# Neighbour maximum: first half of the rows turned, compared, summed and given its statistics inside the loop as an extra group; output stored in two halves

**Profile.** How to read it: one execution, slowest core, us unless ns; L and a number is a source line. 1 busy time by engine, 2 the same in 40 slices (tenths; PEclk the granted TensorE clock), 3 DMA queues, 4 the chain that set the end, 5 groups by cost and what they waited for, 6 DMA issues and landing times.

```text
span 2572.5 us, 23698 instructions
## 1 busy us (share of the span) xinstructions
PE 2394.8 (93%) x7824; PEld 1138.0 (44%) x7889; DVE 1957.8 (76%) x3390; ACT 1000.0 (39%) x1094; POOL 305.3 (12%) x397
## 2 busy tenths in 40 slices
PE   8999999999999999989999996599979999999993
PEld 5444444444444444534444443443435444333442
DVE  5787686767676677579999997776767753899987
ACT  5575765655655555640000003888861011000001
POOL 3000000000000000000000000000000005775240
PEclk9999999999999999899999997899989999999997
DMA  9989898989899888624343422066765787544521
GB/s 360 353 304 347 304 350 307 355 311 336 326 335 345 336 320 337 238 99 156 139 163 131 162 100 115 34 252 272 290 247 216 307 311 255 151 125 129 148 64 33
DMA packets 117075, 608.67 MB, mean 237 GB/s; under 512 B 11040, under 2 KB 15936, under 8 KB 62304
## 3 DMA queue, kind: packets, MB, share of 16 engines
q1 hardware_dynamic: 92016, 513.89, 54.0%
q0 software_dynamic: 19040, 51.31, 6.4%
q10 hardware_dynamic: 5904, 42.01, 4.0%
HBM read 522.95 MB, written 84.21 MB: 236 GB/s over the span
## 4 chain that ended last, share of the span: by engine, by line
PE 66%; DVE 13%; ACT 11%; issue 6%; DMA 2%; POOL 1%; ACTq 0%; SPq 0%; DVEq 0%; POOLq 0%
PE PS L762 29%; PE PS L904 17%; PE PS L998 9%; PE PS L975 5%; DVE OT L2007 4%; PE PS L743 2%; ACT R L1344 2%; DVE R L1884 2%; DVE R L1891 1%; PE PS L733 1%; ACT R L1366 1%; DVE st L1607 1%; POOL V L676 1%; DVE R L1508 1%; DVE R L1518 1%
## 5 line engine op out<-in xcount | busy, mean ns | idle before, releaser
L762 PE MATMUL PS<-A,V 128*128 128x512 f32 x1024 | 490.4, 602 | 1.7
L762 PE MATMUL PS<-A,R 128*128 128x512 f32 x1024 | 490.0, 601 | 1.8 <-issue 0.2
L904 PE MATMUL PS<-R 128*128 128x512 f32 x1024 | 441.1, 592 | 0.0
L975 PE MATMUL PS<-A,R 128*128 128x512 fp8e4 x1536 | 340.2, 382 | 22.4 <-DVE OT L2007 20.8
L1774 DVE SCALAR_TENSOR_TENSOR R<-R,Mt 128x1024 f32<-128x1024 f32 x256 | 322.8, 1280 | 18.1 <-PE PS L904 17.5
L2007 DVE TENSOR_TENSOR OT<-OT,PS 128x2048 f32<-128x2048 f32 x126 | 287.9, 2285 | 33.2 <-PE PS L975 31.0
L904 PEld LDWEIGHTS PS<-R 128*128 128x128 f32 x1024 | 194.3, 190 | 240.2 <-issue 237.8
L1039 ACT ACTIVATE R<-PS,cols 128x512 bf16<-128x512 f32 x256 | 173.2, 677 | 327.1 <-PE PS L733 278.6
L1500 DVE TENSOR_SCALAR R<-R 128x512 bf16<-128x512 bf16 x256 | 74.2, 292 | 279.5 <-ACT R L1039 279.1
L762 PEld LDWEIGHTS PS<-A,R 128*128 128x128 f32 x1024 | 185.6, 191 | 168.9 <-issue 165.6
L762 PEld LDWEIGHTS PS<-A,V 128*128 128x128 f32 x1024 | 185.5, 191 | 168.5 <-issue 165.2
(11 more groups left out here) (262 smaller groups left out, 2659.1 us busy)
## 6 DMA issues: line engine op xcount, KB each, us to landing
A<-in_adjT SPq DMA_DIRECT2D x200, 2048.0 KB, 8.7
onehot_d<-R POOLq DMA_DIRECT2D x128, 256.0 KB, 7.0
A<-s_d SPq DMA_DIRECT2D x16, 2048.0 KB, 14.3
A<-onehot_d SPq DMA_DIRECT2D x32, 1024.0 KB, 6.8
s_d<-R ACTq DMA_DIRECT2D x16, 1024.0 KB, 6.9
s_d<-OT ACTq DMA_DIRECT2D x16, 1024.0 KB, 7.5
s_d<-X ACTq DMA_DIRECT2D x8, 1024.0 KB, 9.9
A<-in_adjT SPq DMA_DIRECT2D x8, 1024.0 KB, 5.2
```

Of the source, the lines that this page charges most:

```text
L762: ins = pe.matmul(bank(k), v[:, blk(h, it, b ^ swapped(p)) + jj, :], A[b][:, jj * HALF + k * BANK:jj * HALF + (k + 1) * BANK], start=it == ...
L904: last = pe.matmul(agg_bank(q, k, e), Y[:, k, s, :], QA[:, n % 4, e * BANK:(e + 1) * BANK], start=s == 0, stop=s == NT - 1)
L975: last = pe.matmul(bank(4 * (g % 2) + i), OP[:, e, j, :], hot[:, k, j % HOTS, i * BANK:(i + 1) * BANK], start=e == 0, stop=e == 2)
```

**Starting point.**

| what | value |
|---|---|
| median of 3 runs | 2566.54 us (2565.52 to 2573.94) |
| profiled execution, its own time | 2574.12 us |
| its span | 2572.5 us |
| PE / DVE / ACT / POOL busy | 93% / 76% / 39% / 12% |
| 2440 to 2500 us: PE / DVE busy | 60.00 / 52.92 of 60 us, granted clock 1.00 |
| L2021, joining `V` and the turned tiles, x8 | 2530.62 to 2536.21 us, 0.69 us each |
| L2026 to L2028, the flag's small operations | 2540.70 to 2541.27 us |
| L679 on GpSimd to L2031, then to the next VectorE operation | 2541.46 to 2541.87, then to 2542.95 us |
| L2069, `X + V`, 128x4096 | 4.43 us |
| L1612 to L1615, from variance to scale | 2555.97 to 2557.06 us |
| DMA share from 2540 to 2573 us | 0.23 of 33 us |

**Reference program.**

```python
def _graph_pool(out, adj):                     # out: 4096 x 128, adj: 4096 x 4096, about 0.8% set, plus the diagonal
    masked = jnp.where(adj_blk[:, :, None] != 0, out[None, :, :], neg)
    return jnp.max(masked, axis=1)             # for each row block

h = input @ weight
out = jnp.maximum(adj @ h + bias, 0.0)
pooled = _graph_pool(out, adj)
x = _layernorm(x + pooled, axis=-1)            # (x - m) / sqrt(v + eps); the kernel's output, 4096 x 128 float32
```

**Change tried.** Ahead of group 116, TensorE turns the 16 finished tiles of the first half as an extra group in the same bank rotation; VectorE joins them to `V` there, and puts the first half's row maximum after group 117, its sum with `X` after group 119, its bn_stats after groups 120 to 123 and its bn_aggr after group 125. After the loop the same is done for the second half alone, with its sum and statistics ahead of the wait for the flag. The slow branch makes sum and statistics of all rows anew. The result is normalised in `V` instead of `X`, and stored in two halves, each as soon as both engines have normalised it.

```diff
+EARLY = 116
+        def turn_of(g):
+            return g + 1 if g >= EARLY else g
             def finish(n):
-                sp.wait_ge(x_ready, n)
-                sp.dma_start(out.rearrange("(t p) c -> p t c", p=P), X[:, :, :]).then_inc(out_st, 16)
-                sp.wait_ge(out_st, 16)
+                out_v = out.rearrange("(t p) c -> p t c", p=P)
+                for h in range(2):
+                    sp.wait_ge(ln_dve, 4 * (n - 1) + 2 * h + 2)
+                    sp.wait_ge(ln_act, 4 * (n - 1) + 2 * h + 2)
+                    sp.dma_start(out_v[:, 16 * h:16 * h + 16, :], V[:, 16 * h:16 * h + 16, :]).then_inc(out_st, 16)
+                sp.wait_ge(out_st, 32)
...
             for g in range(1, 2 * NT * SLOTS):
+                if g == EARLY:
+                    pe.wait_ge(px_free, EARLY - 1)
+                    for t in range(NT // 2):
+                        last = pe.transpose(bank(4 * (EARLY % 2) + t // 4)[:, t % 4 * P:(t % 4 + 1) * P],
+                                            OT[:, t * P:(t + 1) * P], ident[:, :])
+                    last.then_inc(px_full, 1)
                 group(g)
             pe.wait_ge(x_ready, 4)
-            transposes(lambda t: OT[:, t * P:(t + 1) * P])
+            for g in range(4, 8):
...
-            normalise(5, X, X)
+            normalise(5, V, V)
...
+                if g == EARLY:
+                    first = V[:, 0:16, :].rearrange("p t c -> p (t c)")
+                    dve.wait_ge(px_full, EARLY + 1)
+                    dve.wait_ge(best_in, 16 * NT)
+                    dve.tensor_tensor(first, first, PS[:, 4 * (EARLY % 2) * BANK:(4 * (EARLY % 2) + 4) * BANK], ALU.max)\
+                        .then_inc(px_free, 1)
...
+                if g == EARLY + 1:
+                    row_max(0)
+                if g == EARLY + 3:
+                    add_x(0)
+                if g in range(EARLY + 4, EARLY + 8):
+                    v_stats(g - EARLY - 4)
+                if g == EARLY + 9:
+                    v_spread(0)
...
-            for g in range(8):
-                dve.wait_ge(ms_full, n_m + g + 1)
+            for g in range(4, 8):
+                dve.wait_ge(ms_full, n_m + g - 3)
...
-            after(did(dve.tensor_reduce(rowm, V[:, :, :], AX.X, ALU.max)))
+            row_max(1)
...
             dve.sem_inc(bad_made, 1)
+            add_x(1)
+            for g in range(4, 8):
+                v_stats(g)
+            v_spread(1)
             dve.wait_ge(bad_all, 1)
...
-            after(did(dve.tensor_tensor(X[:, :, :], X[:, :, :], V[:, :, :], ALU.add)))
-            normalise(X, X)
-            dve.sem_inc(x_ready, 1)
```

More of the change, by code:

```diff
@@ L234, in program @@
         dnv = sem("dnv")
+        again = sem("again")
         block = ctx.enter_context(nc.Block())
@@ L967, in group @@
                     pe.wait_ge(a_in[b], 16 * (USES_POOL + A_L1[b]) + 16 * SLOTS * (c // NBUF + 1))
-                if g > 1:
-                    pe.wait_ge(px_free, g - 1)
+                n = turn_of(g)
+                if n > 1:
+                    pe.wait_ge(px_free, n - 1)
                 if g == NT // 2 * SLOTS:
@@ L974, in group @@
                     for i in range(4):
-                        last = pe.matmul(bank(4 * (g % 2) + i), OP[:, e, j, :],
+                        last = pe.matmul(bank(4 * (n % 2) + i), OP[:, e, j, :],
                                          hot[:, k, j % HOTS, i * BANK:(i + 1) * BANK], start=e == 0, stop=e == 2)
@@ L1016, in _ @@
             for g in range(1, 2 * NT * SLOTS):
+                if g == EARLY:
[4 more added lines that the diff above has]
+                    last.then_inc(px_full, 1)
                 group(g)
             pe.wait_ge(x_ready, 4)
-            transposes(lambda t: OT[:, t * P:(t + 1) * P])
+            for g in range(4, 8):
+                m = misc()
+                for k in range(4):
+                    t = 4 * g + k
+                    last = pe.transpose(m[:, k * P:(k + 1) * P], OT[:, t * P:(t + 1) * P], ident[:, :])
+                last.then_inc(ms_full, 1)
         @block.scalar
@@ L1995, in greatest, with row_max, add_x, v_stats @@
                                   AX.X, ALU.max).then_inc(g_used, 1)
+            def row_max(h):
+                did(dve.tensor_reduce(rowm[:, 16 * h:16 * h + 16], V[:, 16 * h:16 * h + 16, :], AX.X, ALU.max))
+            def add_x(h):
+                after(own.n)
+                did(dve.tensor_tensor(V[:, 16 * h:16 * h + 16, :], V[:, 16 * h:16 * h + 16, :],
+                                      X[:, 16 * h:16 * h + 16, :], ALU.add))
+            def v_stats(g):
+                after(own.n)
+                for t in range(4 * g, 4 * g + 4):
+                    did(dve.bn_stats(st6[:, 0, t, :], V[:, t, :]))
+            def v_spread(h):
+                after(own.n)
+                for t in range(16 * h, 16 * h + 16):
+                    did(dve.bn_aggr(mv[:, 0, t, :], st6[:, 0, t, :]))
             for g in range(2 * NT * SLOTS):
@@ L1999, in _ @@
                 half = OT[:, h * HALF:(h + 1) * HALF]
-                src = PS[:, 4 * (g % 2) * BANK:(4 * (g % 2) + 4) * BANK]
-                dve.wait_ge(px_full, g + 1)
+                if g == EARLY:
[4 more added lines that the diff above has]
+                        .then_inc(px_free, 1)
+                n = turn_of(g)
+                src = PS[:, 4 * (n % 2) * BANK:(4 * (n % 2) + 4) * BANK]
+                dve.wait_ge(px_full, n + 1)
                 if g % (NT * SLOTS) == 0:
@@ L2005, in _ @@
                 else:
-                    dve.wait_ge(px_free, g)
+                    dve.wait_ge(px_free, n)
                     dve.tensor_tensor(half, half, src, ALU.max).then_inc(px_free, 1)
+                if g == EARLY + 1:
[6 more added lines that the diff above has]
+                    v_spread(0)
                 if g == parts_at:
@@ L2013, in _ @@
                     greatest(t)
-            dve.wait_ge(px_free, 2 * NT * SLOTS)
-            dve.wait_ge(best_in, 16 * NT)
+            dve.wait_ge(px_free, 2 * NT * SLOTS + 1)
             dve.sem_inc(x_ready, 1)
             n_m = 137
-            for g in range(8):
-                dve.wait_ge(ms_full, n_m + g + 1)
+            for g in range(4, 8):
+                dve.wait_ge(ms_full, n_m + g - 3)
                 m = bank(4 + (n_m + g) % 4).rearrange("p (t c) -> p t c", c=P)
@@ L2022, in _ @@
                     .then_inc(ms_free, 1)
-            dve.wait_ge(ms_free, n_m + 8)
-            after(did(dve.tensor_reduce(rowm, V[:, :, :], AX.X, ALU.max)))
+            dve.wait_ge(ms_free, n_m + 4)
+            row_max(1)
+            after(own.n)
             after(did(dve.tensor_reduce(bad[:, 3:4], rowm, AX.X, ALU.min)))
@@ L2066, in _ @@
                     dve.wait_ge(dn, t1 + 4)
-            with dve.Else():
-                pass
-            after(did(dve.tensor_tensor(X[:, :, :], X[:, :, :], V[:, :, :], ALU.add)))
-            normalise(X, X)
-            dve.sem_inc(x_ready, 1)
+                dve.tensor_tensor(V[:, :, :], V[:, :, :], X[:, :, :], ALU.add).then_inc(again, 1)
+                dve.wait_ge(again, 1)
+                for t in range(NT):
+                    dve.bn_stats(st6[:, 0, t, :], V[:, t, :]).then_inc(again, 1)
+                dve.wait_ge(again, NT + 1)
+                for t in range(NT):
+                    dve.bn_aggr(mv[:, 0, t, :], st6[:, 0, t, :]).then_inc(again, 1)
+                dve.wait_ge(again, 2 * NT + 1)
+            with dve.Else():
+                after(own.n)
+            lns.n += 1
+            dve.tensor_scalar(rstd[:, 0, :], mv[:, 0, :, 1], EPS, None, ALU.add).then_inc(ln_var, 1)
+            dve.wait_ge(ln_std, lns.n)
+            after(did(dve.reciprocal(rstd[:, 0, :], rstd[:, 0, :])))
+            dve.scalar_tensor_tensor(out=st6[:, 0, :, 0], in0=mv[:, 0, :, 0], scalar=-1.0,
+                                     in1=rstd[:, 0, :], op0=ALU.mult, op1=ALU.mult).then_inc(ln_mean, 1)
+            for g in range(0, 8, 2):
+                for t in range(4 * g, 4 * g + 4):
+                    ins = dve.tensor_scalar(V[:, t, :], V[:, t, :], mv[:, 0, t, 0:1], rstd[:, 0, t:t + 1],
+                                            ALU.subtract, ALU.mult)
+                ins.then_inc(ln_dve, 1)
 _INS = ["x", "xT", "adj", "adjT", "W1", "f1", "W2", "f2", "ff0", "ff0T", "ff1T", "attc", "g1", "b1", "g2", "b2",
```

**Effect.** New time over old: 0.9963, so close to no change.

The changed kernel took 2561.1 us (median of 8 runs, 2557.57 to 2564.97) against 2571.84 us for the kernel before (median of 8 runs, 2565.52 to 2574.68, the three given above among them). The ratio is 0.9963 with a 95% interval of 0.9951 to 0.9976. The profiled execution had a span of 2563.3 us.

What follows compares the result with a forecast made beforehand. TensorE was taken to bound the loop near its end, with a mostly VectorE chain behind it. 14.7 us saved behind the loop less 8.7 paid in it gave 6.0 us net, to 2560.5 us; range 2555.5 to 2566.

Steps and rivals of the forecast that it cites:

- the 14.7 us of the chain: Behind the loop: 11.7 us of halved work and vanished wait leave the chain, plus 3 us from the split store.
- VectorE would become the bound in the last twelve groups: End of the loop: VectorE replaces TensorE as bound, so most of the moved VectorE work is paid again there.
- The moved row maximum, sum and statistics: In the loop on VectorE: 2.2 + 2.2 + 3.1 + 1.1 = 8.6 us, against eleven gaps of 0.30, 3.3 us.
- The loop's price: Loop's end: 2.7 + 8.6 - 3.3 = 8.0 us later, with 0.7 added for gaps, 8.7 us.
- gaps between the added operations: In the loop on VectorE: some 0.05 us between added operations, 0.7 us in all.
- The transposes: In the loop on TensorE: 16 added transposes cost 2.7 us, by 5.37 for 32.
- The joins: Behind the loop: half of the eight joins leave the chain, about 2.5 us of 5.6.
- The wait for GpSimd's reduction: Behind the loop: the 0.6 us wait is gained, as the second half's work covers it.
- bn_stats was to save 3.1 us: Behind the loop: half of bn_stats leaves the chain, 3.1 of 6.28 us.
- The store's 3 us: End of the kernel: the first half is sent while ScalarE makes the second, saving 3 us.
- The rival: Loop's end: stalled TensorE gets half clock, four groups take 5.2 us, not 2.59; about 2571 us; chance of slower 0.05.
- The reason given for doubting it: On TensorE near the loop's end: half clock is doubted, as the clock is 1.00 where it runs and stalls are short.

**Why the prediction was right, and where its steps missed.**

The main cause of the outcome: the chain behind the loop became 14.6 us shorter, because half of its VectorE work left it and half of the store left early, and the loop became 7.7 us longer, because VectorE has little idle time in it. That is 6.9 us net, 0.27%, by the traces. Of these, 3.0 us come from the store cut in two and 2.9 from the first half's row maximum, sum and statistics (8.05 us less behind the loop, with the flag's part, and 5.15 more inside). The last 1.0 us is that of the transposes and joins (3.59 less behind, 2.56 more inside), and it is no more than what a higher granted clock gave them.

The forecast was 14.7 less 8.7, 6.0 us, 0.23%. Two timings gave 0.37%, outside the 0.3% within which the forecast put the gain with a chance of 0.65, and 0.20%, inside it. That the time itself came within 0.6 us of the forecast, 2561.1 against 2560.5, is luck: the forecast stood on a median of three runs, 2566.54 us, which later medians of the same kernel (2570 to 2572 us) put some 5 us too low, and the gain between the medians, 10.7 us, was 4.7 more than forecast. Only 0.9 us of that lies in the changed part; the second timing of the changed kernel gave 2564.6 us.

That the 14.7 us of the chain were met is in part luck too: the joins saved 1.1 us more than forecast, by the clock, and the flag and bn_stats saved 0.6 and 0.4 less. With the clock's share of about 1.2 us taken off, the net gain would be some 5.7 us, an estimate from the joins' point below.

Point by point:

- That VectorE would become the bound in the last twelve groups and the work moved there would mostly be paid again: so it was. With only the transposes and the join left in the loop, the loop grew by 2.56 us instead of 7.71, and the chain behind it took 9.4 us more than in the changed kernel; the timed ratio fell back to 0.9992.
- The moved row maximum, sum and statistics were put at 8.6 us, 3.3 of them hidden in VectorE's idle gaps. By their starts they take 8.6 us in the loop, and 5.15 were paid, so 3.4 were hidden: this step held.
- The loop's price was put at 8.0 us plus 0.7 for gaps between the added operations; it was 7.7. There are no such gaps: an added operation that doesn't wait for the one ahead of it starts some 0.08 us before that one's end (the join at 2495.85 us behind a maximum that ends at 2495.93). This term was to be left out.
- The transposes were put at 2.7 us, half of 5.37 for 32. They took 1.92 at full clock; the 32 of before ran without a wait between them, at a granted clock of 0.75, and that clock stretched them (in a run with VectorE's last wait moved ahead of the flag, which leaves the taken branch empty, 16 took 3.67 us at half clock throughout). The price of the extra group was still 2.56 us, as the next group's matmuls then waited another 0.62 us for VectorE to free the banks of the group ahead of it. The number was nearly right, for half of a wrong reason.
- The joins were to save 2.5 us (half of the 5.6 named with it would be 2.8); the stretch with them became 3.59 us shorter. At full clock four joins take 2.48 us, one every 0.60, so by an estimate four fewer save 2.4 us. The other 1.2 us come from the clock, which was granted in full in the changed kernel's traces during the last transposes, and is partly halved in both traces of the kernel before. In the run with the empty branch, at half clock, the stretch with its four joins took 1.23 us longer than in the changed kernel. Whether the change itself brought the higher clock, these traces don't show.
- The wait for GpSimd's reduction, 0.6 us, was to be gained. The wait did vanish, but the flag's small operations, reduction and branch together took 2.24 us against 2.25: behind the branch VectorE needs 0.51 us to go on instead of 0.16, and a wait in the branch that is taken costs 0.22. This step failed. Neither leaving the added work out of the slow branch nor emptying the branch that is taken brought the 0.51 us down, and its cause stays open.
- bn_stats was to save 3.1 us and saved 2.69: sixteen tiles take 3.59 us, 0.224 each against 0.196. The new code waits after every four, and one bn_stats follows another every 0.19 us in the trace but only after 0.31 us across such a wait.
- The store's 3 us were 2.99. With the output stored by one DMA again, normalisation and store took 15.4 us instead of 12.4.
- The rival, that TensorE's stalls would halve its clock in the loop, did not come true: 1.00 was granted there with 29.50 of 34 us busy. The reason given for doubting it, that the clock is 1.00 where TensorE runs, did not hold for the last 32 transposes of the kernel before, which ran at 0.75.

**What to carry to other kernels.**

Work moved from a serial tail into a loop is free only as far as the loop's idle time on that very engine reaches: here some 0.3 us a group, 3.4 us in all, against 8.6 us of moved work, so that 5.15 us were paid again. The cheapest gain was of another kind, a store cut in two so that its first half travels while the second is still being made: 3.0 of the 6.9 us for no added work. When a tail of some 40 us is compared between two kernels, look at the granted clock there first: it changed a stretch of four joins by 1.2 us between two kernels whose code up to there is the same.

**What was not expected of the hardware.**

GpSimd's reduction over partitions took 0.38 us before, with VectorE idle, and 2.48 us in the changed kernel, where VectorE began a sum of two arrays 0.05 us earlier; it ended at 2543.65 us, 0.24 us after that sum. In the kernel that left only the transposes and the join in the loop, two such sums follow each other, and the reduction took 2.48 us again. First the kernel before, then that one (the profile's times on GpSimd are rough):

```profile
2541.46 0.38 POOL L679 PARTITION_ALL_REDUCE R<-R  x1 [61.36 <-DVEq L2029]
```

```profile
2536.04 4.62 DVE L2024 TENSOR_TENSOR V<-V,X 128x2048 f32<-128x2048 f32 x2
2536.09 2.48 POOL L687 PARTITION_ALL_REDUCE R<-R  x1 [60.78 <-DVEq L2079]
```

The Trainium skill, page "SBUF — State Buffer", section "SBUF: two separate sides", says that VectorE and GpSimd share a pair of ports under an exclusive lock: a VectorE instruction with two inputs in SBUF and a GpSimd instruction that reads SBUF take turns, and whichever starts second waits for the other's whole instruction. That the reduction lasted until 0.24 us after the first sum in both kernels agrees with that; no wait the other way shows, as the two sums together took 4.62 us, twice 2.29 and a gap of 0.04, though the reduction still ran when the second began. No run tried another cause. It cost nothing here, as the flag is wanted only after bn_aggr.

In the last transposes TensorE was granted its full 2.4 GHz in the two traces of the changed kernel and in that of the kernel with the output stored by one DMA, 1.2 GHz throughout in that of the kernel whose taken branch was emptied, and some of each in the other four, the two of the kernel before among them. In all of them it had stood idle for 2.4 to 2.8 us just before. What decides it stays open.
